# Three of eight key tiles by DMA transpose, q and k split straight from PSUM, and the row maximum ahead of the reciprocal

**Trace summary.** One profiled execution on the slowest core, in us unless ns is written; L12 is line 12 of the kernel. 1 busy time (PEld: TensorE's weight loads), 2 busy tenths in 40 slices (PEclk: granted clock), 3 DMA queues, 4 the chain that ended last, 5 costly groups with the idle time before them and its releaser, 6 DMA issues.

```text
span 542.5 us, 8506 instructions; the slowest of 8 cores (538.8 to 542.5 us)
## 1 busy us (share of the span) xinstructions
PE 504.6 (93%) x2656; PEld 374.7 (69%) x2656; DVE 382.7 (71%) x692; ACT 382.5 (70%) x721; POOL 407.8 (75%) x490
## 2 busy tenths in 40 slices
PE   1999899999999999999989989999999999999997
PEld 1777677767666767677668867776766666676675
DVE  3844777777777777886483377777777787778743
ACT  2366788788878888876224587888888878888730
POOL 1654978888888888888353377888888888888830
PEclk9999999999999999999989999999999999999999
DMA  7044747556565765631000747655575565455214
GB/s 235 28 84 131 128 100 123 108 122 126 123 121 114 126 122 119 121 60 39 11 0 14 201 87 118 103 121 100 119 133 103 112 106 100 97 98 97 48 29 148
DMA packets 91292, 55.26 MB, mean 102 GB/s; under 512 B 73072, under 2 KB 73200, under 8 KB 91248
## 3 DMA queue, kind: packets, MB, share of 16 engines
q1 hardware_dynamic: 90816, 54.29, 49.8%
q10 hardware_dynamic: 432, 0.42, 0.3%
HBM read 10.65 MB, written 2.10 MB: 23 GB/s over the span
## 4 chain that ended last, share of the span: by engine, by line
PE 48%; POOL 23%; DVE 13%; ACT 7%; issue 5%; DMA 2%; POOLq 0%; SPq 0%; ACTq 0%
POOL probs L375 8%; PE ps_s L920 8%; PE ps_t L937 8%; PE ps_qk L857 6%; PE ps_s L1010 5%; POOL pair L390 5%; PE ps_pv L956 5%; PE ps_s L868 4%; DVE probs_t_low L731 4%; PE ps_s L896 3%; POOL pair L387 3%; DVE neg_max L719 3%; PE ps_pv L967 3%; ACT probs L526 3%; POOL va L415 3%
## 5 line engine op out<-in xcount | busy, mean ns | idle before, releaser
L526 ACT ACTIVATE probs<-ps_s,neg_max 128x1024 f32<-128x1024 f32 x128 | 143.1, 1118 | 51.5 <-DVE neg_max L719 50.1
L375 POOL TENSOR_SCALAR probs<-probs,row_inv 128x1024 f32<-128x1024 f32 x128 | 144.3, 1127 | 34.6 <-DVE row_inv L725 25.8
L719 DVE TENSOR_REDUCE neg_max<-ps_s 128x1 f32<-128x1024 f32 x128 | 154.5, 1207 | 0.0
L920 PE MATMUL ps_s<-k_lh,q_parts 128*128 128x512 f32 x512 | 149.4, 413 | 4.5 <-issue 4.0
L731 DVE TENSOR_TENSOR probs_t_low<-ps_t,probs_t 128x384 f16<-128x384 f32 x256 | 130.2, 550 | 17.8 <-ACT probs_t L537 15.1
L537 ACT ACTIVATE probs_t<-ps_t 128x384 fp32r<-128x384 f32 x256 | 111.2, 488 | 26.4 <-PE ps_t L937 25.3
L937 PE MATMUL ps_t<-cst,probs 128*128 128x128 f32 x768 | 109.5, 278 | 11.9 <-DVE probs_t_low L731 10.9
L937 PEld LDWEIGHTS ps_t<-cst,probs 128*128 128x128 f32 x768 | 86.2, 140 | 48.1 <-issue 31.9
L920 PEld LDWEIGHTS ps_s<-k_lh,q_parts 128*128 128x128 f32 x512 | 86.9, 189 | 20.0 <-issue 7.1
L857 PE MATMUL ps_qk<-xn,wqk 128*128 128x512 f32 x336 | 95.0, 393 | 0.0
L390 POOL TENSOR_TENSOR pair<-probs,pair 128x256 f16<-128x256 f32 x128 | 86.5, 676 | 10.7
(11 more groups left out here) (72 smaller groups left out, 520.8 us busy)
## 6 DMA issues: line engine op xcount, KB each, us to landing
k_lh<-qk_part SPq DMA_DIRECT2D x64, 128.0 KB, 2.3
q_parts<-qk_part SPq DMA_DIRECT2D x32, 256.0 KB, 3.1
q_parts<-qk_part SPq DMA_DIRECT2D x64, 128.0 KB, 3.2
raw<-weights SPq DMA_DIRECT2D x31, 256.0 KB, 2.9
pair_t<-pair SPq DMA_TRANSPOSE x128, 2.5
out<-xin SPq DMA_DIRECT2D x8, 256.0 KB, 2.1
xin<-x SPq DMA_DIRECT2D x3, 512.0 KB, 9.8
xin<-x SPq DMA_DIRECT2D x2, 256.0 KB, 5.5
```

The costliest lines, as they stand in the source:

```text
L375: nc.gpsimd.tensor_scalar(probs[:, s, :], probs[:, s, :], row_inv[:, g % 4:g % 4 + 1], PROB_SCALE, ALU.mult, ALU.mult).then_inc(s_norm, 1)
L526: nc.scalar.activation(probs[:, g % LAG, :].rearrange("p (b n) -> p b n", b=2), ps_s[:, b:b + 2, :], ACT.Exp, bias=neg_max[:, g % 4:g % 4 ...
L719: nc.vector.reduce_max(neg_max[:, g % 4:g % 4 + 1], ps_s[:, b:b + 2, :], AX.XY, negate=True).then_inc(s_max, 1)
L920: last = nc.tensor.matmul(ps_s[:, b + k, :], q_parts[:, w, s, P * qt:P * qt + P], k_lh[:, s, HALF * k:HALF * k + HALF], start=w == 0, stop ...
```

**Old kernel.**

| what | value |
|---|---|
| time, median of 3 | 546.5 us (546.2 to 567.16) |
| the profiled execution's own time | 544.47 us |
| its span, slowest core | 542.5 us (all cores 538.8 to 542.5) |
| TensorE matmul busy | 504.6 us, 93% |
| GpSimd busy | 407.8 us, 75% |
| VectorE busy | 382.7 us, 71% |
| ScalarE busy | 382.5 us, 70% |
| q1 DMA queue, share of 16 engines' span | 49.8% |
| the chain that ended last | PE 48%, POOL 23%, DVE 13%, ACT 7% |

**Computes.**

```python
for layer in (0, 1):
    xn = group_norm(x, gw, gb)                     # x: [512, 1024] for each image
    q, k, v = (einsum('oc,ct->ot', w, xn) + b for w, b in ((wq, bq), (wk, bk), (wv, bv)))
    # for each of 8 heads, 64 rows of q, k, v
    s = softmax(einsum('ct,cs->ts', q, k) / 8, axis=-1)      # [1024, 1024]
    a = einsum('ts,cs->ct', s, v)
    x = x + einsum('oc,ct->ot', wp, a) + bp
```

**Patch.** KD goes from 2 to 3: GpSimd splits 384 columns of each probability tile, the DMA transposes 384 in two parts, and TensorE transposes five key tiles (three in one bank, two in the other). The split of v follows: three tiles have three bfloat16 parts, five have two. The buffer qk_full is gone: ScalarE writes the high part of q and k from PSUM with the shift, VectorE subtracts it from PSUM for the low part (GpSimd's pass is gone), and q's scale is put into its weights, which are split in two instructions. TensorE's next projection into the same bank waits for the low part. In each step VectorE does the row maximum of this tile ahead of the reciprocal of the last. One unit's low weights per layer move from GpSimd to VectorE. The DMA scratch size is given as 1024.

```diff
 TERMS = ((0, 0), (0, 1), (1, 0))
-KD = 2
+KD = 3
 KP = QT - KD
-KB = KP // 2
+KB = (KP + 1) // 2
+BANK_TILES = ((0, KB), (KB, KP))
+VA0 = 8 * 1024 - 6 * KP * P
 CD = P * KD
...
                                             v_two[:, :, t, CH:P], ALU.subtract).then_inc(s_vthird, 1)
-                def qk_low(i):
-
-                    pool.wait_ge(s_qkhigh, 16 * n + i + 1)
-                    nc.gpsimd.tensor_tensor(qk_part[:, 1, :], qk_full[:, :], qk_part[:, 0, :].bitcast(F32),
-                                            ALU.subtract).then_inc(s_qklow, 1)
-
                 def split_out(k, before, count):
...
                     pool.wait_ge(s_o, NG * n + k + 1)
-                qk_low(0)
-                v_last(0)
-                v_last(1)
-                qk_low(1)
-                weight_low(n, 0)
+                for t in range(KD):
+                    v_last(t)
                 for g in range(G + LAG):
-                    if qk_piece(g - 1) and qk_piece(g - 1)[2] == 3 * CT:
-                        qk_low(qk_piece(g - 1)[0])
                     if 1 <= g <= G:
...
             for n in range(N):
-                def qk_out(i):
+                def qk_high(i):
                     act.wait_ge(s_qk, 16 * n + i + 1)
-                    if i:
-
-                        act.wait_ge(s_qklow, 16 * n + i)
-                    nc.scalar.activation(qk_full[:, :], qk_bank(i), ACT.Identity, bias=qk_shift[:, n, i // 2:i // 2 + 1],
-                                         scale=qk_scale[:, :]).then_inc(s_qkfull, 1)
-
-                def qk_high(i):
-
-                    act.wait_ge(s_qkfull, 16 * n + i + 1)
                     if i:
...
                         act.wait_ge(s_qput[s][k], Q_PUTS * count)
-                    nc.scalar.activation(qk_part[:, 0, :], qk_full[:, :], ACT.Copy).then_inc(s_qkhigh, 1)
+                    nc.scalar.activation(qk_part[:, 0, :], qk_bank(i), ACT.Identity,
+                                         bias=qk_shift[:, n, i // 2:i // 2 + 1]).then_inc(s_qkhigh, 1)
                 def v_one(t):
...
                     q = P * (g % 4)
-                    nc.scalar.activation(probs_t[:, KB * b:KB * b + KB, q:q + P],
-                                         ps_t[:, b, 0:P * KB].rearrange("p (k q) -> p k q", k=KB),
+                    lo, hi = BANK_TILES[b]
+                    nc.scalar.activation(probs_t[:, lo:hi, q:q + P],
+                                         ps_t[:, b, 0:P * (hi - lo)].rearrange("p (k q) -> p k q", k=hi - lo),
                                          ACT.Copy).then_inc(s_phigh, 1)
...
                                          ACT.Copy).then_inc(s_ohigh, 1)
-                qk_out(0)
                 qk_high(0)
                 v_one(0)
-                qk_out(1)
                 v_one(1)
+                v_one(2)
                 v_next(0)
-                v_high(2)
+                v_high(3)
                 v_next(1)
-                v_high(3)
                 qk_high(1)
+                v_next(2)
                 for t in (4, 5, 6):
...
                         probs_high(g - LAG, 1)
-                    if qk_piece(g - 1) and qk_piece(g - 1)[2] == 3 * CT:
-                        qk_high(qk_piece(g - 1)[0])
                     if 1 <= g <= G and not exp_early(g - 1):
...
                     if qk_piece(g) and qk_piece(g)[2] == 3 * CT:
-                        qk_out(qk_piece(g)[0])
+                        qk_high(qk_piece(g)[0])
                     if g in COPY_AT:
...
                                             ALU.subtract).then_inc(s_xlow, 1)
+            def weight_low(n, i):
+
+                dve.wait_ge(s_whigh, units_done(n, i))
+                if i == 0:
+
+                    dve.wait_ge(s_wlow, units_done(n - 1, UNITS - 1))
+                raw_i, high, low = raw[:, i % RAW, :], unit_parts(i)[:, 0, :].bitcast(F32), unit_parts(i)[:, 1, :]
+                if USES[i][0] == "qk":
+
+                    nc.vector.scalar_tensor_tensor(q_or_k(low, 0), q_or_k(raw_i, 0), SCALE, q_or_k(high, 0), ALU.mult,
+                                                   ALU.subtract)
+                    nc.vector.tensor_tensor(q_or_k(low, 1), q_or_k(raw_i, 1), q_or_k(high, 1), ALU.subtract).then_inc(s_wlow, 1)
+                else:
+                    nc.vector.tensor_tensor(low, raw_i, high, ALU.subtract).then_inc(s_wlow, 1)
+
             nc.vector.memset(minus_half[:, :], -0.5).then_inc(s_half, 1)
...
                     q = P * (g % 4)
-                    nc.vector.tensor_tensor(probs_t_low[:, KB * b:KB * b + KB, q:q + P],
-                                            ps_t[:, b, 0:P * KB].rearrange("p (k q) -> p k q", k=KB),
-                                            probs_t[:, KB * b:KB * b + KB, q:q + P].bitcast(F32),
+                    lo, hi = BANK_TILES[b]
+                    nc.vector.tensor_tensor(probs_t_low[:, lo:hi, q:q + P],
+                                            ps_t[:, b, 0:P * (hi - lo)].rearrange("p (k q) -> p k q", k=hi - lo),
+                                            probs_t[:, lo:hi, q:q + P].bitcast(F32),
                                             ALU.subtract).then_inc(s_plow, 1)
-                def weight_low(i):
-
-                    dve.wait_ge(s_whigh, units_done(n, i))
-                    if i == 1:
-
-                        dve.wait_ge(s_wlow, units_done(n, 0))
-                    parts = unit_parts(i)
-                    nc.vector.tensor_tensor(parts[:, 1, :], raw[:, i % RAW, :], parts[:, 0, :].bitcast(F32),
-                                            ALU.subtract).then_inc(s_wlow, 1)
+                def qk_low(i):
+
+                    dve.wait_ge(s_qkhigh, 16 * n + i + 1)
+                    nc.vector.scalar_tensor_tensor(qk_part[:, 1, :], qk_bank(i), qk_shift[:, n, i // 2:i // 2 + 1],
+                                                   qk_part[:, 0, :].bitcast(F32), ALU.add, ALU.subtract).then_inc(s_qklow, 1)
                 def out_sum(k):
...
                                                    out_tile(j), ALU.add, ALU.add).then_inc(s_y, 1)
+                qk_low(0)
                 for t in range(KD):
                     v_minus_one(t)
-                for t in range(KD, QT):
+                for t in range(KD, 4):
                     v_low(t)
+                qk_low(1)
+                for t in range(max(4, KD), QT):
+                    v_low(t)
+                weight_low(n, 0)
                 for g in range(G + LAG):
+                    if qk_piece(g - 1) and qk_piece(g - 1)[2] == 3 * CT:
+                        qk_low(qk_piece(g - 1)[0])
                     if g >= LAG:
...
                         out_sum(SUM_AT[g])
+                    if g < G:
+                        row_max(g)
                     if 1 <= g <= G and not exp_early(g - 1):
                         row_inverse(g - 1)
-                    if g < G:
-                        row_max(g)
                     if exp_early(g):
...
                     if g in SPLIT_AT and (n < N - 1 or SPLIT_AT[g] < FIRST_NEXT):
-                        weight_low(SPLIT_AT[g])
+                        weight_low(n, SPLIT_AT[g])
                     if g == PARTIAL_AT:
...
                     if lo == 0:
-                        pe.wait_ge(s_qkfull, 16 * n + i)
+                        pe.wait_ge(s_qklow, 16 * n + i)
                     for j in range(lo, hi):
...
                     if g == 0:
-                        pe.wait_ge(s_qkfull, 16 * n + 2)
+                        pe.wait_ge(s_qklow, 16 * n + 2)
                         pe.wait_ge(s_coef, CT * (n + 1))
...
                             pe.wait_ge(s_plow, 2 * G * n + 2 * g + b - 1)
-                        for k in range(KB):
-                            c = KD + KB * b + k
+                        for k in range(BANK_TILES[b][1] - BANK_TILES[b][0]):
+                            c = KD + BANK_TILES[b][0] + k
                             last = nc.tensor.transpose(ps_t[:, b, P * k:P * k + P], probs[:, g % LAG, P * c:P * c + P],
...
                         pe.wait_ge(s_phigh, 2 * G * n + 8 * k + 7 + b)
-                        for kt in range(KB * b, KB * b + KB):
+                        for kt in range(*BANK_TILES[b]):
                             nc.tensor.matmul(ps_pv[:, :], v_view[:, h, kt, :], probs_t[:, kt, :], start=kt == 0, stop=False)
...
                     for kt in range(KD):
-                        nc.tensor.matmul(ps_pv[0:CH, :], v_third[:, h, kt, :], pair_t[:, k % 2, kt, :], start=False,
+                        r = [slice(CH * ((KP + j) % 2), CH * ((KP + j) % 2) + CH) for j in range(2)]
+                        nc.tensor.matmul(ps_pv[r[0], :], v_third[:, h, kt, :], pair_t[:, k % 2, kt, :], start=False,
                                          stop=kt == KD - 1)
-                        last = nc.tensor.matmul(ps_pv[CH:P, :], v_two[:, h, kt, 0:CH], pair_t[:, k % 2, KD + kt, :],
```

(26 more changed lines are left out.)

**Predicted.** GpSimd, together with TensorE, sets the loop's pace: 109.7 us without waits, 110.8 to 112.9 with them, against 110. Over two loops that adds 3 to 11 us; the low end gives 549 us, range 537 to 560.

**After the run.** New time over old: 1.0784, so slower.

The kernel after takes 588.65 us (median of 4 runs, 587.75 to 590.13) against 546.37 us before: a ratio of 1.0784, with a 95% interval of 1.0755 to 1.0813. It is 42.3 us slower.

What follows compares the result with a forecast made beforehand.

Steps and rivals of the forecast that it cites:

- GpSimd is full, and its work per round does not shrink: Attention loop, 110 to 220 us: GpSimd loses 10.2 us and 0.6 of gaps, gains 10.2 and 3.6; 109.7 against 110.
- The cheaper transposes can't be used: Attention loop: TensorE loses one of six transposes per tile, about a sixth of that work, unusable while GpSimd is full.
- A third to all of the present waits for the reciprocal is kept: GpSimd's 3.2 us of row_inv waits, 110 to 220 us: window 0.7 to 2.6% longer, 3 to 11 us over both loops.
- The next projection waits for VectorE's low part: Projection of q and k, strongest way to slower: about 0.68 us in each of 32 rounds, 22 us, so 568 us.

**Why the prediction was wrong.**

It gave 549 us, 537 to 560; the kernel took 588.7, 7.8% over the kernel before.

The main cause: TensorE, busy 93% of the span before, saves 4.9 us of work and stands 50.5 us longer in three places, because its next work now waits for instructions that stand late in VectorE's queue and for pairs of float16 parts that GpSimd finishes late. It waits 21.4 us more ahead of the transposes, 10.8 more at the projection of q and k and 18.3 more for the transposed pair. Each of the three parts of the change makes the kernel slower by itself: the maximum ahead of the reciprocal to 563.9 us, the split of q and k from PSUM to 571.7, the third tile by DMA to 580.2. Together they cost 42.3 us and not the sum of 16, 24 and 33 us, since one wait hides another.

- *GpSimd is full, and its work per round does not shrink.* The work was right. The subtraction that makes the pair of 384 columns took 919 ns for 975 forecast, the copy ahead of it 517 for about 600; GpSimd's busy time per normalisation went from 2.95 us (97.4 us in 110 over 33 of them) to 2.94 (91.2 over 31). That it is full held where the third tile came alone and GpSimd kept the low part of q and k: there it had no wait in those 110 us, and the kernel took 580.2. In the full change it was not full: it waited 12.3 us of the 110 for reciprocals.
- *The cheaper transposes can't be used.* The outcome was right: their busy time fell by 15.5 us, and their idle time rose by 21.4, to 33.3. The reason given, a full GpSimd, covers a part: 14.4 us end with its normalisation, 18.6 with VectorE's low part of earlier transposes.
- *A third to all of the present waits for the reciprocal is kept.* This term was mis-sized. The prediction named the maximum of 1.2 us ahead of the reciprocal and then priced it with the waits of the old order, at 3 to 11 us over both loops. From 110 to 220 us the waits became 12.3 us in place of 3.2, over the span 75.0 in place of 25.8. Once in a round of four tiles the row sum of a tile is ready when VectorE has just begun a 1.21 us maximum; in the round shown GpSimd stands 1.12 us for it. With the reciprocal put first again the kernel took 572.3 us, 16.4 less. That is under half of the 36 us that 32 such waits add up to: 61.4 of the 75.0 us stayed, as GpSimd then stood 0.97 to 1.36 us in the same place for a sum that was itself late. In the kernel before the new order alone costs 16.4 us as well, and not by waiting only: GpSimd waits 14.9 us more, its normalisations, one in each round now beside VectorE's split of weights, take 9.1 us more, and its copies 7.2 less.
- *The next projection waits for VectorE's low part.* The prediction had this mechanism as the strongest way to a slower end, at 22 us and 568 us, left it out of its 549 us and gave it too little weight. With the split from PSUM alone the kernel took 571.7 us, with 16.0 us of waits for the low part at the projection. The bank had been free after one copy by ScalarE; now it is held until VectorE, behind a maximum, has read it a second time. With a copy ahead of both parts the same kernel took 550.7 us, and with the projection moved out of the step that follows a full bank 539.3 us, 1.3% faster than before. The Trainium skill, Perfetto Trace Analysis, section Matmuls, says that independent matmul groups should rotate through PSUM banks, so that emptying one overlaps the next group; the trace agrees from the other side, as this kernel has one bank for it in the loop and paid 16.0 us when emptying took longer.
- *The pair's way by DMA.* This step was missing. The transpose of 384 columns lands 2.8 us after its issue, of 256 2.5 us, but it starts when GpSimd is done. With GpSimd late, TensorE's products of the pair with v wait: 20.1 us in place of 1.8 over the span, 29.0 with the third tile alone.

The three parts do not add up, and in the full change no single one is the whole. There, the reciprocal put first gives back 16.4 us, two tiles by DMA in place of three 9.8 us, and a projection in three pieces, none of them right after a full bank, gives back none: the kernel then took 593.4 us, and TensorE stood 42.3 us for the pair. With that projection and the reciprocal first together 28 us come back (560.3), and with two tiles as well 49 us (539.3). So the order, which costs 16.4 us in the full change and 7.1 beside the split with two tiles, costs 33.1 us where the projection is moved (593.4 against 560.3): what a part costs depends on which other wait is there to hide it. What is left open is how much of the 24.2 us of the split alone is the wait itself: the waits for the low part were 16.0 us, and their removal brought 21.0 and 32.4 us, so other waits shortened with it, and a part of the 32.4 may be a gain of the moved projection by itself.

**What to carry to other kernels.**

A pass that moves to another engine also moves into that engine's order: before counting its time, ask what it releases (a PSUM bank, a row factor), who waits for that, and what long instruction can stand ahead of it. Giving a full engine less to do does not help if the release that the busiest engine needs becomes later: with q and k split from PSUM and nothing else changed in the tiles or the order, GpSimd had 45.3 us less to do and the kernel took 24.2 us longer. And where three engines are near their limits, test the parts of a change one by one, as a wait that is removed in one place may only show up in the next.

**What the runs showed of the hardware that was not expected.**

GpSimd's normalisation took 1.12 us nearly always, but up to 1.60 us where VectorE worked on two SBUF operands at the same time. In every run with the maximum first the longest was 1.60 to 1.61 us, as in the rounds looked at the reciprocal that releases GpSimd is followed at once by a split of weights on VectorE; with the reciprocal first it was 1.14 in the kernel before and with the full change otherwise kept (1.67 with the third tile alone). VectorE pays as well, as its 128x256 subtraction shows in the kernel after (first row; min, median and max ns of 16), while with q and k split from PSUM alone its mean was 579 ns (second row):

```profile
L660 DVE TENSOR_TENSOR wqk<-raw,wqk x16: 417/1251/1253, 14.2 to 492.0; 128x256 fp32r<-128x256 f32 x16
```

```profile
L659 DVE TENSOR_TENSOR wqk<-raw,wqk 128x256 fp32r<-128x256 f32 x16 | 9.3, 579 | 0.0
```

The Trainium skill, SBUF — State Buffer, section Who interferes with whom, says that a VectorE instruction with two SBUF inputs contends with a GpSimd instruction that reads SBUF, by an exclusive lock, and that the order of issue decides which of them blocks. The trace agrees: a normalisation that began 0.08 us after a 0.69 us subtraction, with 0.61 us of that to run, took 0.48 us longer, and a subtraction that began with 0.99 us of a normalisation to run took 0.83 us longer. With the new order alone in the kernel before this made GpSimd's normalisations 9.1 us longer in all; what that costs the whole kernel was not measured by itself.
